# The start and the end of an attention and expert kernel: fills moved between engines, first stacks in halves, last values early

### What does this kernel compute?

```python
xn = (x - mean(x)) / sqrt(var(x) + 1e-05)            # x: (32, 256, 128)
q, k, v = (heads(xn @ W.T + b) for W, b in ((Wq, bq), (Wk, bk), (Wv, bv)))   # 16 heads of 8
scores = einsum('bhqd,bhkd->bhqk', q, k) / sqrt(8)
attn = softmax(where(causal, scores, -inf), axis=-1)
attention = (attn @ v).reshape(b, s, d) @ Wo.T + bo
logits = einsum('btd,ed->bte', xn, gate_w)
top_val, top_idx = top_k(logits, 2)
y_all = einsum('btd,edm->btem', xn, We)
experts = sum(take_along_axis(y_all, top_idx[..., None], axis=2) * softmax(top_val)[..., None], axis=2)
out = x + attention + experts
```

### Which lines change?

- The fills of kstack move from ScalarE to VectorE (it now fills both stacks of each buffer), the fills of vaug from VectorE to GpSimd, all four ahead of slot 0.
- GpSimd makes the mask rows around and ahead of the first variances; it still makes 1/sqrt (spread), but the first three normalisations are done by VectorE. The third bf16 part of sequences 0 and 1 is made by VectorE too.
- VectorE halves the first three inputs as soon as TensorE has turned them, and ScalarE copies them after that, not before.
- TensorE projects sequence 1 before the product for the bias.
- The transfers of the stacks are written by heads; those of sequence 0 are made in two halves of 8 heads, and its first six score items wait for the first half alone.
- In the last two slots the values of groups 0 and 1 of the last sequence are made in the slot before the last (items 9 and 11), those of groups 2 and 3 at items 2 and 4 of the last slot.

```diff
-                    sp.wait_ge(dve_stack, s + PRE + 2)
-                    sp.wait_ge(act_stack, s + PRE)
+                    sp.wait_ge(dve_stack, 2 * (s + PRE + 1))
                     sp.wait_ge(ld_zero, 16 * NB)
-                rows = scr.rearrange("a (d h) t -> (a d) (h t)", h=H)
-                qs, ks = (st[pre.buf][:].rearrange("p h t -> p (h t)") for st in (qstack, kstack))
-                sp.wait_ge(dma_scratch_q, upto(pre, unit=16))
-                for r in range(PARTS):
-                    n = PART_ROWS + (ZERO_ROWS if r == PARTS - 1 else 0)
-                    sp.dma_start(qs[r * PART_ROWS:r * PART_ROWS + n], rows[0:n]).then_inc(dma_stack[pre.buf], 16)
-                sp.wait_ge(dma_scratch_k, upto(pre, per=2, unit=16))
-                for r in range(PARTS):
-                    turned = PART_ROWS + ZERO_ROWS + r * HD
-                    sp.dma_start(ks[r * PART_ROWS:(r + 1) * PART_ROWS],
-                                 rows[turned:turned + PART_ROWS]).then_inc(dma_stack[pre.buf], 16)
+                rows = scr.rearrange("a (d h) t -> (a d) h t", h=H)
+                qs, ks = qstack[pre.buf], kstack[pre.buf]
+                def load(heads, sem):
+                    sp.wait_ge(dma_scratch_q, upto(pre, unit=16))
+                    for r in range(PARTS):
+                        n = PART_ROWS + (ZERO_ROWS if r == PARTS - 1 else 0)
+                        sp.dma_start(qs[r * PART_ROWS:r * PART_ROWS + n, heads], rows[0:n, heads]).then_inc(sem, 16)
+                    sp.wait_ge(dma_scratch_k, upto(pre, per=2, unit=16))
+                    for r in range(PARTS):
+                        turned = PART_ROWS + ZERO_ROWS + r * HD
+                        sp.dma_start(ks[r * PART_ROWS:(r + 1) * PART_ROWS, heads],
+                                     rows[turned:turned + PART_ROWS, heads]).then_inc(sem, 16)
+                if s == -PRE:
+                    load(slice(0, H // 2), dma_first)
+                    load(slice(H // 2, H), dma_stack[pre.buf])
+                else:
+                    load(slice(0, H), dma_stack[pre.buf])
...
+            def spread(nxt):
                 pool.wait_ge(dve_mv, upto(nxt))
                 stand_alone(pool, pool_passed)
                 g.tensor_scalar(var_eps[:], mv[:, :, 1], 1.0, EPS, ALU.mult, ALU.add).then_inc(pool_eps, 1)
                 pool.wait_ge(pool_eps, upto(nxt))
+                pool.wait_ge(xn_done, upto(nxt + (-1)))
+                stand_alone(pool, pool_passed)
                 g.tensor_tensor(rstd[:], var_eps[:], minus_half[:], ALU.pow).then_inc(pool_rstd, 1)
...
+            def fill_vaug(b):
+                g.memset(vaug[b][:], 0.0).then_inc(pool_zero, 1)
+                pool.wait_ge(pool_zero, 1 + b)
+                vv = vaug[b][:].rearrange("p q h c -> p (q h c)")
+                ins = g.memset(bass.AP(tensor=vv.tensor, offset=vv.offset + HD,
+                                       ap=[list(vv.ap[0]), [VGRP * VW, QT * H // VGRP], [VW + OW, VGRP]]), 1.0)
+                ins.then_inc(pool_fill, 1)
...
-            normalise(Seq(0, 0))
-            mask_steps()
-            normalise(Seq(0, 1))
-            part3(Seq(0, 0))
-            normalise(Seq(0, 2))
-            part3(Seq(0, 1))
+            g.memset(q_steps[:], 0.0).then_inc(pool_const, 1)
+            g.memset(k_steps[:], 0.0).then_inc(pool_const, 1)
+            pool.wait_ge(pool_const, CONSTS)
+            mask_step(0)
+            mask_step(1)
+            spread(Seq(0, 0))
+            mask_step(2)
+            g.affine_select(out=k_steps[:], in_=k_steps[:], compare_op=ALU.is_ge, fill=1.0,
+                            base=-MASK_ROW, pattern=[[0, P]], channel_multiplier=1).then_inc(pool_steps, 1)
+            fill_vaug(0)
+            spread(Seq(0, 1))
+            fill_vaug(1)
+            spread(Seq(0, 2))
+            fill_vaug(2)
+            fill_vaug(3)
...
-            def fill_keys(b):
-                a.copy(kstack[b][HALF:P].rearrange("p h (q t) -> p (h q) t", q=QT),
-                       k_steps[HALF:P].unsqueeze(1).to_broadcast([HALF, H * QT, P])).then_inc(act_stack, 1)
+            act.wait_ge(pool_const, 2)
+            a.activation(table_load[:], minus_half[:], ACT.Exp)
+            act.wait_ge(dve_weights, 1)
+            a.copy(wqk_hl[:, 0], w_high[:, 0:2]).then_inc(act_weights, 1)
+            for k in range(NXT):
+                round_input(Seq(0, k))
+                act.wait_ge(dve_halves, upto(Seq(0, k), per=2))
+                copy_input(Seq(0, k))
+                if k == 0:
+                    act.wait_ge(ld_bqk, 16 * 2)
+                if k < PRE:
+                    part1(Seq(0, k))
+                    part2(Seq(0, k))
             def between(s):
                 if s == 0:
                     act.wait_ge(dve_weights, 3)
                     a.copy(we_hl[:, 0], w_high[:]).then_inc(act_weights, 1)
-                if s < 2:
-                    fill_keys(s + 2)
-            act.wait_ge(pool_const, 2)
-            a.activation(table_load[:], minus_half[:], ACT.Exp)
-            act.wait_ge(dve_weights, 1)
-            a.copy(wqk_hl[:, 0], w_high[:, 0:2]).then_inc(act_weights, 1)
-            copy_input(Seq(0, 0))
-            round_input(Seq(0, 0))
-            act.wait_ge(ld_bqk, 16 * 2)
-            part1(Seq(0, 0))
-            part2(Seq(0, 0))
-            copy_input(Seq(0, 1))
-            round_input(Seq(0, 1))
-            part1(Seq(0, 1))
-            part2(Seq(0, 1))
-            copy_input(Seq(0, 2))
-            round_input(Seq(0, 2))
-            act.wait_ge(pool_steps, 2 * STEPS + 1)
-            fill_keys(1)
...
-                dve.wait_ge(act_xnT, upto(nxt))
+            def halve_input(nxt, s):
+                if s < 0:
+                    dve.wait_ge(pe_xnT, upto(nxt))
+                else:
+                    dve.wait_ge(act_xnT, upto(nxt))
...
-            def fill_vaug(b):
-                v.memset(vaug[b][:], 0.0).then_inc(dve_zero, 1)
-                dve.wait_ge(dve_zero, 2 + b)
-                vv = vaug[b][:].rearrange("p q h c -> p (q h c)")
-                ins = v.memset(bass.AP(tensor=vv.tensor, offset=vv.offset + HD,
-                                       ap=[list(vv.ap[0]), [VGRP * VW, QT * H // VGRP], [VW + OW, VGRP]]), 1.0)
-                ins.then_inc(dve_fill, 1)
+            def first_normalised(nxt):
+                dve.wait_ge(pool_rstd, upto(nxt))
+                dve.wait_ge(pe_xnT, upto(nxt + (-1)))
+                stand_alone(dve, dve_passed)
+                for q in range(QT):
+                    ins = v.tensor_scalar(xn[:, q, :], x_sb[nxt.buf][:, q, :], mv[:, q, 0:1], rstd[:, q:q + 1],
+                                          ALU.subtract, ALU.mult)
+                ins.then_inc(xn_done, 1)
+            def first_part3(pre):
+                for c in range(2):
+                    dve.wait_ge(act_part2, upto(pre, per=2, k=c + 1))
+                    dve.wait_ge(dma_scratch_q, upto(pre + (-1), unit=16))
+                    dve.wait_ge(dma_scratch_k, upto(pre + (-1), per=2, unit=16))
+                    stand_alone(dve, dve_passed)
+                    v.tensor_tensor(parts[:, c, 2, :], rest[:, c, :], parts[:, c, 1, :], ALU.subtract).then_inc(part3_done, 1)
             def fill_stack(stack, steps):
                 v.tensor_copy(stack[HALF:P].rearrange("p h (q t) -> p (h q) t", q=QT),
                               steps[HALF:P].unsqueeze(1).to_broadcast([HALF, H * QT, P])).then_inc(dve_stack, 1)
-            def between(s):
-                if s < NB - 1:
-                    fill_vaug(s + 1)
-                if s < 2:
-                    fill_stack(qstack[s + 2], q_steps)
-                if s == 0:
-                    dve.wait_ge(ld_we, 16)
-                    dve.wait_ge(act_weights, 1)
-                    high_half(we_sb[:], w_high[:]).then_inc(dve_weights, 1)
-                    dve.wait_ge(dve_weights, 3)
-                    low_half(we_sb[:], w_high[:], we_hl[:, 1]).then_inc(dve_weights, 1)
+            def fill_stacks(b):
+                fill_stack(qstack[b], q_steps)
+                fill_stack(kstack[b], k_steps)
             v.memset(bv_wide[:], 0.0).then_inc(dve_zero, 1)
             measure(Seq(0, 0))
@@ -769,28 +783,42 @@
             high_half(wqk_sb[:], w_high[:, 0:2]).then_inc(dve_weights, 1)
             dve.wait_ge(dve_weights, 1)
             low_half(wqk_sb[:], w_high[:, 0:2], wqk_hl[:, 1]).then_inc(dve_weights, 1)
-            halve_input(Seq(0, 0))
+            first_normalised(Seq(0, 0))
             measure(Seq(0, 1))
             moments(Seq(0, 1))
+            halve_input(Seq(0, 0), -3)
+            first_normalised(Seq(0, 1))
+            measure(Seq(0, 2))
+            moments(Seq(0, 2))
+            dve.wait_ge(ld_bqk, 16 * 2)
+            take_rest(Seq(0, 0))
+            first_part3(Seq(0, 0))
+            halve_input(Seq(0, 1), -2)
+            dve.wait_ge(pool_const, CONSTS)
+            dve.wait_ge(pool_steps, 2 * STEPS + 1)
```

(106 more changed lines are left out.)

### What did one profiled run look like?

The page is one execution under the profiler, slowest core; times in us unless marked ns, Lnnn a source line. Parts: engine busy times, 40 slices in busy tenths (PEclk is TensorE's granted clock), DMA queues, the critical chain, the costliest instruction groups (busy, mean ns, idle before and its releaser), DMA issues.

```text
span 533.7 us, 17265 instructions
## 1 busy us (share of the span) xinstructions
PE 484.4 (91%) x6274; PEld 397.5 (74%) x6274; DVE 420.5 (79%) x1108; ACT 400.8 (75%) x1063; POOL 349.4 (65%) x563
## 2 busy tenths in 40 slices
PE   1275678999999999999999999999999999999995
PEld 1153557788888888888888888888888888787863
DVE  3686466888888889888888888888988888887741
ACT  2525376787888888888888888888888888887774
POOL 6641345677777777777777777777777777864533
PEclk9975578999999999999999999999999999999999
DMA  4663345555566566665546565555666656553000
GB/s 123 163 153 67 78 104 146 125 143 139 133 143 145 134 143 152 150 152 149 144 117 167 127 154 140 143 134 142 147 155 155 151 133 156 127 123 72 14 12 22
DMA packets 64053, 67.79 MB, mean 127 GB/s; under 512 B 6752, under 2 KB 59104, under 8 KB 59104
## 3 DMA queue, kind: packets, MB, share of 16 engines
q1 hardware_dynamic: 63968, 66.68, 51.5%
HBM read 44.90 MB, written 21.23 MB: 124 GB/s over the span
## 4 chain that ended last, share of the span: by engine, by line
PE 77%; DMA 7%; ACT 5%; DVE 4%; issue 3%; SPq 2%; POOL 1%; POOLq 0%; DVEq 0%; ACTq 0%
PE m L805 19%; PE oT_ps L873 16%; PE scoreT_ps L849 10%; PE score_ps L829 10%; PE scoreT_ps L854 6%; DMA qstack<-mT 6%; PE score_ps L823 5%; PE m L956 3%; PE m L913 3%; PE m L974 2%; ACT upper L520 2%; PE m L888 2%; DVE negmax L606 1%; ACT kstack L563 1%; PE m L981 1%
## 5 line engine op out<-in xcount | busy, mean ns | idle before, releaser
L606 DVE TENSOR_REDUCE negmax<-score_ps 128x2 f32<-128x512 f32 (+1 forms) x384 | 249.9, 678 | 61.9 <-PE score_ps L829 57.0
L475 ACT ACTIVATE probs<-scoreT_ps 128x512 f32<-128x512 f32 x384 | 216.6, 603 | 85.5 <-PE scoreT_ps L854 44.8
L379 POOL TENSOR_TENSOR fours<-lower,upper 128x512 f32<-128x512 f32 x64 | 81.7, 1277 | 62.4 <-ACT upper L520 62.4
L805 PE MATMUL m<-we_hl,xnT_hl 128*128 128x512 f32 x384 | 115.6, 423 | 0.0
L849 PE MATMUL scoreT_ps<-qstack,kstack 123*128 123x128 bf16 (+1 forms) x1024 | 102.3, 222 | 12.1 <-DMA qstack<-mT 9.7
L829 PE MATMUL score_ps<-kstack,qstack 72*128 72x128 bf16 (+1 forms) x1024 | 104.3, 224 | 9.6 <-DVE negmax L606 9.3
L873 PE MATMUL oT_ps<-probs,vaug 128*32 128x256 f32 (+1 forms) x2048 | 99.1, 335 | 0.0
L849 PEld LDWEIGHTS scoreT_ps<-qstack,kstack 123*128 123x128 bf16 (+1 forms) x1024 | 70.1, 99 | 26.1 <-issue 20.4
L829 PEld LDWEIGHTS score_ps<-kstack,qstack 72*128 72x128 bf16 (+1 forms) x1024 | 72.6, 100 | 12.5 <-DVE negmax L606 11.9
L873 PEld LDWEIGHTS oT_ps<-probs,vaug 128*32 128x32 f32 x2048 | 58.3, 111 | 30.2 <-issue 2.2
L520 ACT ACTIVATE upper<-m,weight 128x128 f32<-128x128 f32 x256 | 73.1, 376 | 8.2 <-PE m L805 8.2
(11 more groups left out here) (79 smaller groups left out, 646.0 us busy)
## 6 DMA issues: line engine op xcount, KB each, us to landing
kstack<-scratch SPq DMA_DIRECT2D x96, 192.0 KB
scratch<-parts SPq DMA_DIRECT2D x64, 192.0 KB, 2.3
qstack<-scratch SPq DMA_DIRECT2D x64, 192.0 KB
qstack<-scratch SPq DMA_DIRECT2D x32, 256.0 KB
x_sb<-in_x SPq DMA_DIRECT2D x32, 128.0 KB, 2.3
scratch<-parts SPq DMA_DIRECT2D x32, 128.0 KB, 1.9
out<-out_sb SPq DMA_DIRECT2D x32, 128.0 KB, 3.6
qstack<-mT SPq DMA_DIRECT2D x64, 8.0 KB, 2.1
```

The source lines that it names most:

```text
L379: g.tensor_tensor(fours[:, :, q, :], lower[:, :, q, :], upper[:, :, q, :], ALU.add).then_inc(pool_sum, 1)
L475: a.activation(o, i, ACT.Exp, scale=SCALE).then_inc(act_exp, 1)
L606: v.tensor_reduce(o, score_ps[n % 2][:].rearrange("p (h k) -> p h k", h=w), axis=AX.X, op=ALU.max, negate=True).then_inc(dve_max, 1)
L805: ins = tn.matmul(o, l, r, start=first, stop=l is low)
```

### How long did it take before?

| | before |
|---|---|
| median of 3 runs | 535.9 us |
| profiled execution: time, span | 535.46 us, 533.7 us |
| TensorE matmul busy | 484.4 us (91%) |
| VectorE, ScalarE busy | 420.5 us (79%), 400.8 us (75%) |
| GpSimd busy | 349.4 us (65%) |
| mean granted TensorE clock | 0.961 |
| stretch 0 to 10 us: TensorE busy, granted clock | 0.89 us, 1.00 |
| stretch 10 to 20 us | 4.34 us, 1.00 |
| stretch 20 to 30 us | 3.57 us, 1.00 |
| stretch 30 to 40 us | 6.90 us, 0.71 |
| stretch 40 to 50 us | 4.45 us, 0.50 |
| stretch 50 to 60 us | 4.23 us, 0.50 |
| stretch 60 to 70 us | 9.44 us, 0.75 |
| stretch 108 to 122 us (14 us) | 14.00 us, 1.00 |
| stretch 510 to 520 us | 9.06 us, 1.00 |
| stretch 520 to 534 us (14 us) | 8.04 us, 0.95 |

### What was predicted before the run?

TensorE was taken to bound the steady part, and a chain of fills, stack transfers and queued maxima transfers the start. Gains of 9 + 2.5 + 1 + 0.5 = 13 us take 535.9 to about 523; forecast 523.5 us, range 519 to 529.

### What happened to the run time?

Change in run time: -1.6%.

The changed kernel took 527.43 us, the median of 4 runs (526.25 to 529.22); the kernel before took 535.9 us in the same comparison (535.47 to 536.52). The ratio is 0.9844, with a 95% interval of 0.9811 to 0.9877: faster by 8.5 us, or 1.6%.

What follows compares the result with a forecast made beforehand.

Steps and rivals of the forecast that it cites:

- scoring starts near 22 us, 5 us earlier: Start: fills end near 16, first half of stacks lands near 21, VectorE's second-pair fill precedes its first maximum; 5 us earlier.
- the 0.4 foreseen: Ahead of scoring: the first normalisation, 1.59 us on GpSimd, becomes perhaps 0.4 us on VectorE.
- the third stacks go out near 39 us and the first maxima land near 49.7, 9 us earlier: After first slot: VectorE fills replace ScalarE's 3.6 us fill; stacks from 47.7, maxima from 58.4; 9 us including the first 5.
- 2.5 us more at the second landing of the maxima: Next ScalarE kstack fill, at 68.7, goes too; VectorE's own fills still precede its maxima, so 2.5 us gained.
- 1.2 us for a fill: After the first slot: assumed length of a fill on VectorE, against 3.6 us on ScalarE.
- 1 us for the fill of vaug: Later than the kstack fills: VectorE no longer does this fill, gaining 1 us.
- 0.5 us gained by the early values at the end: End: two groups of values leave the last slot (1.44 us) but delay an expert product; net 0.5 us gained.
- The delay of the expert product: End: the moved values delay an expert product on which ScalarE waits, cutting the 1.44 us to net 0.5 us.
- nothing is given back in the steady part: Steady part: TensorE has no idle to absorb the 13 us gain, so 535.9 becomes about 523.
- The fear of transfers cut into pieces of 512 bytes: Every slot: 512-byte stack pieces, not 8 KB rows, delay maxima 1 us in 32 slots; 555 us; slower 0.05.
- The sum of 13 us: Whole kernel: total gain of the forecast, 9 + 2.5 + 1 + 0.5 us.
- 12.5 were foreseen: Start: the terms of 9 us to the first maxima, 2.5 us at the next fill and 1 us for vaug.

### Why was the prediction right or wrong?

The main cause of the 8.5 us is the start: the fills, the first stacks and the work ahead of them let the small transfers of the maxima land earlier, and the first output of the kernel left VectorE 10.2 us earlier (91.13 to 80.94 us). Some 1.5 to 2 us of that were lost again at the end. The medians say the same: with the end alone put back to its old form the kernel gained 9.85 us over the kernel before (534.7 to 524.85 us), and with the new end alone in the kernel before it lost 2.1 us (534.29 to 536.4).

The 10.2 us can be followed through three steps in traces. With only the work ahead of the first slot changed (first normalisations and third parts on VectorE, mask rows earlier) the first output came at 87.56 us; with the new fills as well, at 83.12; with the first stacks in halves as well, at 80.94. Read so, the fills gave 4.4 us, the work ahead of the first slot 3.6 us and the halves 2.2 us. Taken the other way, all old fills put back into the changed kernel cost 3.8 us and the whole first stacks 2.2 us. The steps carry scatter. Two traces with the same start differed by 1.1 us in the first output and two others by 0.2, and in both pairs the second landing of the maxima differed by 1.4 us. By that landing (81.35 and 79.98 us before, then 77.88, 73.40, and 69.95 and 71.34 with the whole new start) the three parts are 2.1 to 3.5 us for the work ahead of the first slot (3.8 us between medians), 4.5 for the fills and 2.1 to 3.4 for the halves. The fills are the largest part in either count; the order of the other two is not settled.

The measured 527.43 us lies in the foreseen range of 519 to 529, but 3.9 us above the 523.5 forecast: the end lost time, and the start gave less than was foreseen. Step by step:

1. Foreseen: scoring starts near 22 us, 5 us earlier, as VectorE's fills of the second pair stand ahead of its first maximum. Right: the first score product started at 21.46 us instead of 26.84, the first maximum at 22.39 instead of 27.46. A normalisation on VectorE took 0.60 us, not the 0.4 foreseen.
2. Foreseen: the third stacks go out near 39 us and the first maxima land near 49.7, 9 us earlier. Right: 39.38 and 49.05, which is 9.3 us earlier (8.6 in the other two traces of the same starts). The reason that the prediction gave laid the weight on ScalarE's fill of 3.6 us. That is only a part: with the kstack fills of buffers 1 to 3 made by ScalarE again, but nothing else, the stacks went out 0.7 us later and the first output came 1.5 us later. With all fills in their old order they went out 3.3 us later, as VectorE's fills stood ahead of the weights, these ahead of ScalarE's copy, and this ahead of the fill. What counted was the sequence of fills on the path to one transfer. On the length of that fill the Trainium skill ("ScalarE: Activation LUTs", section "What ACT_TABLE_LOAD costs") states 186 ns and 0.833 ns for each element of a partition with immediate scale and bias, which gives an estimate of 3.6 us for 4096 elements. By that rule, the trace agrees, with 3.60 us.
3. Foreseen: 2.5 us more at the second landing of the maxima, as the next fill of ScalarE goes too. In the profiled pair it landed 11.4 us earlier in all, 2.1 more than the first. The other two traces of the same starts have 8.6 us (79.98 to 71.34), which is 0.1 more than at the first landing (57.19 to 48.64). So the direction is right in one pair, and the size is not settled: on the mean of both pairs it is 1.1 us. One reason why it is small is in all three traces in which VectorE makes both of these fills: the prediction took 1.2 us for a fill, and this one took 2.30 or 2.31 us, as GpSimd was adding tiles meanwhile; in the changed kernel it stands in the chain of waits. Behind the landing, the 114 matrix products to the first output took 10.99 us at a mean granted clock of 0.71, where before they took 9.78 at 0.83. The prediction had no term for the clock; but a trace with the start of before had 10.97 us at 0.71 too, so this is scatter and not a price of the change.
4. Foreseen: 1 us for the fill of vaug that VectorE no longer does. Between the first and the second output the changed kernel took 14.60 us instead of 15.51. In the traces with that fill on VectorE this distance was 15.2 to 15.5 us, in those without it 14.6 to 15.1: about right, somewhat less on the mean (15.4 against 14.8).
5. Foreseen: 0.5 us gained by the early values at the end. This step failed, in its sign. The 31st output came 14.00 us behind the 30th instead of 12.33, and the last one gained only 0.14 us. With the late values put back the distance was 12.34 us again; in the kernel before, with the early values alone, it was 13.99 us and the time rose from 534.29 to 536.4 us (ratio 1.0043, interval 1.0011 to 1.0075). In all eight traces it is 12.3 us with the late and 14.0 us with the early values. The delay of the expert product had been named, but sized too small. The values of group 1 wait for an exponential themselves, so ScalarE started to scale the last product 13.55 us behind the 30th output instead of 11.4; the last exponentials are behind this scaling in ScalarE's order. In the last slot the values on the chain of waits did shrink, from 3.03 to 1.76 us, but the exponentials on it grew from 0.85 to 1.96 us, as they had become later.
6. Foreseen: nothing is given back in the steady part, as TensorE has no idle there. This was too simple. From the second to the 30th output the changed kernel took 404.96 us in the profiled execution, and 402.7 to 403.5 in the other seven traces, that of before among them. In single slots of about 14.4 us TensorE waits for a landing of the maxima; the longest such slot took 15.61 us, where the small transfer was 4.09 us long in the chain. As the same steady code took 403.04 us with only the end put back, this is scatter of transfers and not a price of the change.
7. The fear of transfers cut into pieces of 512 bytes did not come true: the changed kernel moved 64,281 packets, 228 more than before, for the same 67.79 MB.

The sum of 13 us was 4.5 us above the measured 8.5. The end accounts for 2 to 2.6 of these: 0.5 foreseen gained, 1.5 lost in the profiled pair and 2.1 between medians. The start gave 9.85 us between medians where 12.5 were foreseen, 2.65 less. Both shortfalls together are 4.7 to 5.3 us, which is as near to 4.5 as these medians allow. The profiled pair alone differs by 7.6 us at the last output, 5.4 less than 13: 2.0 at the end, 1.4 at the start (11.1 of 12.5) and 1.95 in the steady part.

### What carries over to other kernels?

A one-off fill is priced by what it ends later than everything else on the way to the same transfer, so its place in the order is to be read before its length. A product moved into a slot "with room" stands ahead of everything behind it on its engine: look for the engine that waits for the next product, and for what that engine does afterwards in its own order. Where small transfers queue behind large ones on one queue, everything that brings the large ones forward brings the small ones forward too, and the last wait of the start is read from the landing of the small ones.

### What did the runs show of the hardware?

- The granted clock fell at the very end in some executions. In the 4 us ahead of the last output it was 1.00 before and after the change, but 0.62 with the early values alone in the kernel before and 0.50 with kstack filled by ScalarE; the last output then came 9.64 and 10.71 us behind the one before it, not 8.87 or 9.01. The last four products of TensorE took 0.73 us before and after the change, and 1.24 us with the early values alone in the kernel before, where the clock had gone to the lower of its two levels, 1.2 GHz. The clock was under 1.00 there in four of the five traces with early values and in one of the three without; whether the early values bring this about is not shown.
- VectorE's fill of kstack took 1.22 us, but 2.30 us where GpSimd was adding tiles, and GpSimd's sum took 2.13 us where most of its instances take 1.27. The timeline of the changed kernel:

```profile
57.49 1.86 POOL L392 TENSOR_TENSOR fours<-lower,upper 128x512 f32<-128x512 f32 x1 [2.21 <-ACT upper L542]
...
58.13 2.30 DVE L772 COPY kstack<-k_steps 64x4096 bf16<-64x4096 bf16 x1
...
59.43 2.13 POOL L431 TENSOR_TENSOR pairs<-fours 128x512 f32<-128x512 f32 x1
```

  The Trainium skill ("SBUF — State Buffer", section "SBUF: two separate sides") states that a copy of VectorE in a two-port mode and an operation of GpSimd hold a shared pair of ports for a whole instruction, so that one blocks the other. The traces fit that: where they overlapped the fill took 1.1 us longer, and GpSimd's two operations 0.6 and 0.9 us. With this fill made by ScalarE instead, in a copy of 3.60 us that ran across the same sum, GpSimd's sum took 1.27 us. Which mode the copy of VectorE was in, no run here shows.
